# Expert-weight remainders computed within the last passes, the expert program of TensorE written out tile by tile, and the transposed scores taken four strips at a time

### What does this kernel compute?

```python
x = x + _L0_conv_ref(_gn(x), ...)             # windowed attention on (8, 192, 16, 16)
t = _to_tokens(x)                             # 8 batches x 256 tokens x 192
t = t + _L1_attn_ref(_ln_t(t), ...)           # 12 heads of 16, over the 256 tokens of a batch
t = t + _L1_ffn_ref(_ln_t(t), ...)            # 8 experts, the best 2 for each token

def _L1_ffn_ref(x, gate_w, gate_bank, up_bank, down_bank):
    probs = softmax(einsum('btd,ed->bte', x, gate_w))
    selected_probs, selected_idx = top_k(probs, 2)      # then scaled to a sum of 1
    a = einsum('btd,edh->bteh', x, gate_bank)           # d = 192, h = 384
    u = einsum('btd,edh->bteh', x, up_bank)
    y_all = einsum('bteh,ehd->bted', silu(a) * u, down_bank)
    ...                                                 # the two selected, weighted and summed
```

### What does the change do?

The remainders of the first 128 input rows (`wide_rest`) move into the last two passes and take the place in `w_gu_r[:, e, 0]`; the second chunk with its remainder gets a tile of its own, `last_r`, whose copy by ScalarE comes at the end of the pass with layers 1 and 2, and whose remainder by VectorE acts on 64 partitions in place of 128. Three of the eight `last_parts` stay behind the passes. TensorE's expert loop becomes straight code for each tile, with the next tile's expert number loaded ahead of `down`. In the passes `scores_t_1` takes four strips together in place of two and two.

```diff
@@ ScalarE
-                if on == [2]:
+                if 1 in on and 0 not in on:
                     act.wait_ge(s_wf, 16 * 2 * E)
                     rounded(E - LATE, E)
+                    for e in range(E):
+                        nc.scalar.activation(last_r[:, e], w_gu[:, e, 1], ACT.Copy).then_inc(s_last_hi, 1)
             passes(act, run)
-            for e in range(E):
-                act.wait_ge(s_wide_lo, e + 1)
-                nc.scalar.activation(w_gu_r[:, e, 0], w_gu[:, e, 1], ACT.Copy).then_inc(s_last_hi, 1)
@@ TensorE
                 def scores_t_1(first, last):
-                    for j0 in range(first, last, 2):
-                        both = (j0, j0 + 1)
-                        for j in both:
...
+                    four = range(first, last)
+                    for j in four:
+                        take(RING_BANK[("st", j, 1)], ("st", j), 1)
+                    for t in range(BT):
+                        for k, part in enumerate((k_hi, k_lo)):
+                            for j in four:
+                                g, rows = strip(j)
+                                nc.tensor.matmul(...)
+                        for j in four:
...
-                            (0, tile_hi, wide_lo[:, bass.ds(e, 1)]), (1, tile_hi, w_gu_r[:, bass.ds(e, 1), 1]),
-                            (1, tile_lo, w_gu_r[:, bass.ds(e, 1), 1]))]
+                            (0, tile_hi, w_gu_r[:, bass.ds(e, 1), 0]), (1, tile_hi, last_r[:, bass.ds(e, 1)]),
+                            (1, tile_lo, last_r[:, bass.ds(e, 1)]))]
...
-            with pe.Fori(0, NT // 2) as i:
-                before = None
-                for j, s in ((2 * i + 1, 1), (2 * i + 2, 0)):
-                    e = expert(j)
-                    gate_or_up(j, s, e, 0)
-                    hidden_t(j - 1, 1 - s)
-                    rows_t(j + 1, 1 - s, i + 2)
-                    gate_or_up(j, s, e, 1)
-                    if before is None:
-                        before = expert(j - 1)
-                    down(j - 1, 1 - s, before)
-                    before = e
+            next_e = expert(1)
+            before = e
+            for j in range(1, NT):
+                s, e = j % 2, next_e
+                gate_or_up(j, s, e, 0)
+                hidden_t(j - 1, 1 - s)
+                rows_t(j + 1, 1 - s, (j + 1) // 2 + 1)
+                gate_or_up(j, s, e, 1)
+                if j + 1 < NT:
+                    next_e = expert(j + 1)
+                down(j - 1, 1 - s, before)
+                before = e
@@ VectorE
+            def wide_rest(first, last):
+                for e in range(first, last):
+                    dve.wait_ge(s_wide_hi, e + 1)
+                    nc.vector.tensor_tensor(w_gu_r[:, e, 0], w_gu[:, e, 0], wide_hi[:, e], ALU.subtract).then_inc(s_last, 1)
+            def last_parts(first, last):
+                for e in range(first, last):
+                    dve.wait_ge(s_last_hi, e + 1)
+                    nc.vector.tensor_tensor(last_r[CR:P, e], w_gu[CR:P, e, 1], last_r[CR:P, e],
+                                            ALU.subtract).then_inc(s_last, 1)
+            MIXED = 5
...
+                if on == [2]:
+                    wide_rest(E - 1, E)
+                    last_parts(0, 1)
                 if 2 in on:
                     residual(1, "ob", batch[2], 2)
...
                     layer_norm(1, batch[2])
+                if on == [2]:
+                    last_parts(1, MIXED)
...
+                if 1 in on and 0 not in on:
+                    wide_rest(0, E - LATE)
...
+                if 1 in on and 0 not in on:
+                    wide_rest(E - LATE, E - 1)
                 if 1 in on:
                     normalised(1)
...
-            wide_rest(0)
-            wide_rest(1)
-            for e in range(2, E):
-                wide_rest(e)
-                last_parts(e - 2)
-            last_parts(E - 2)
-            last_parts(E - 1)
+            last_parts(MIXED, E)
             dve.wait_ge(s_meta_ps, 4)
             step(7, nc.vector.tensor_copy(share[:], bank[4][:, 0:SLOTS]))
```

More of the change, by code:

```diff
@@ L198, in program @@
         arena = sb("arena", [P, 2 * N_GATE], F32R)
-        wide_hi, wide_lo = (arena[:, k * N_GATE:(k + 1) * N_GATE].rearrange("p (e n) -> p e n", e=E) for k in range(2))
+        wide_hi, last_r = (arena[:, k * N_GATE:(k + 1) * N_GATE].rearrange("p (e n) -> p e n", e=E) for k in range(2))
         used = [0]
@@ L349, in program @@
         s_wide_hi = sem("s_wide_hi")
-        s_wide_lo = sem("s_wide_lo")
         s_last_hi = sem("s_last_hi")
@@ L930, in scores_t_1 @@
                 def scores_t_1(first, last):
-                    for j0 in range(first, last, 2):
-                        both = (j0, j0 + 1)
-                        for j in both:
-                            r = RING_BANK[("st", j, 1)]
[L936 to L951, removed]
@@ new lines, in scores_t_1 @@
+                    four = range(first, last)
+                    assert last - first == STRIPS
+                    for j in four:
[4 more added lines that the diff above has]
+                                g, rows = strip(j)
+                                nc.tensor.matmul(ps[RING_BANK[("st", j, 1)]][:, t * HW:(t + 1) * HW],
+                                                 part[rows, g, t * P:(t + 1) * P], q_part[rows, g, :],
+                                                 start=(k == 0), stop=False, skip_group_check=True)
+                        for j in four:
+                            g, rows = strip(j)
+                            r = RING_BANK[("st", j, 1)]
+                            mm = nc.tensor.matmul(ps[r][:, t * HW:(t + 1) * HW],
+                                                  ident_b[rows, rows.start + g:rows.start + g + 1].to_broadcast([32, P]),
+                                                  shift[1][rows, :], start=False, stop=True, skip_group_check=True)
+                            if t == BT - 1:
+                                mm.then_inc(filled[r], 1)
@@ L1217, in _ @@
             pe.wait_ge(s_wf, 16 * 2 * E)
-            pe.wait_ge(s_last, E)
+            pe.wait_ge(s_last, 2 * E)
             rows_t(0, 0, 1)
@@ L1223, in _ @@
             gate_or_up(0, 0, e, 1)
-            with pe.Fori(0, NT // 2) as i:
-                before = None
-                for j, s in ((2 * i + 1, 1), (2 * i + 2, 0)):
-                    e = expert(j)
-                    gate_or_up(j, s, e, 0)
-                    hidden_t(j - 1, 1 - s)
-                    rows_t(j + 1, 1 - s, i + 2)
-                    gate_or_up(j, s, e, 1)
-                    if before is None:
-                        before = expert(j - 1)
-                    down(j - 1, 1 - s, before)
-                    before = e
+            next_e = expert(1)
[10 more added lines that the diff above has]
+                before = e
             hidden_t(NT - 1, 0)
-            down(NT - 1, 0, expert(NT - 1))
+            down(NT - 1, 0, before)
         @block.vector
```

### What does the profiler show before the change?

One profiled execution on the slowest core, in us unless ns is written; L12 is line 12 of the kernel. 1 busy time (PEld: TensorE's weight loads), 2 busy tenths in 40 slices (PEclk: granted clock), 3 DMA queues, 4 the chain that ended last, 5 costly groups with the idle time before them and its releaser, 6 DMA issues.

```text
span 550.8 us, 13823 instructions
## 1 busy us (share of the span) xinstructions
PE 455.9 (83%) x4739; PEld 361.7 (66%) x4740; DVE 354.1 (64%) x958; ACT 185.7 (34%) x392; POOL 188.3 (34%) x158
## 2 busy tenths in 40 slices
PE   4977999999999999999998977300599999999990
PEld 2845767677677766777766654300588898888880
DVE  6676686888887888888886644383245544554450
ACT  3332244262352532624425152231122333233320
POOL 5541000013040120220401202084366776676742
PEclk9998899999999999999997756555699999999995
DMA  7961000100000001000011300100133334333431
GB/s 187 374 250 72 1 1 2 36 3 15 19 0 14 19 0 33 0 15 19 0 36 52 137 19 3 33 1 10 39 60 58 61 65 67 57 61 65 67 48 15
DMA packets 20126, 27.73 MB, mean 50 GB/s; under 512 B 5594, under 2 KB 16314, under 8 KB 19970
## 3 DMA queue, kind: packets, MB, share of 16 engines
q0 software_dynamic: 8560, 9.12, 10.2%
q1 hardware_dynamic: 11106, 15.89, 8.8%
q10 hardware_dynamic: 432, 2.36, 1.1%
HBM read 19.46 MB, written 7.90 MB: 50 GB/s over the span
## 4 chain that ended last, share of the span: by engine, by line
PE 65%; DVE 14%; ACT 5%; issue 5%; DMA 4%; POOL 3%; ACTq 0%; SPq 0%; POOLq 0%; DVEq 0%
PE bank L1196 10%; PE bank L866 6%; PE bank L853 6%; PE bank L1041 5%; PE bank L959 4%; PE bank L941 4%; PE bank L926 3%; PE bank L1019 3%; PE bank L1212 3%; DVE top L1481 3%; POOL lists L742 3%; PE bank L895 3%; PE bank L1205 2%; ACT soft L572 2%; DMA out<-soft 2%
## 5 line engine op out<-in xcount | busy, mean ns | idle before, releaser
L724 POOL TENSOR_TENSOR ln_rstd<-ln_var,half 128x2 f32<-128x2 f32 x16 | 11.3, 709 | 199.3 <-DVE ln_var L1397 191.0
L765 POOL DMA_INDIRECT out<-soft x39 | 61.6, 1579 | 37.0 <-SPq L496 17.0
L1481 DVE TENSOR_REDUCE top<-bank 128x2 f32<-128x512 f32 x96 | 61.0, 684 | 14.8 <-PE bank L926 14.7
L742 POOL DMA_INDIRECT lists<-entry,place_u x32 | 45.6, 1426 | 61.3 <-DVE place_u L1471 54.0
L1634 DVE TENSOR_TENSOR tile_lo<-bank,tile_hi 128x256 fp32r<-128x256 f32 x40 | 17.0, 425 | 74.1 <-ACT tile_hi L661 74.1
L572 ACT ACTIVATE soft<-bank 128x512 f32<-128x512 f32 x96 | 49.6, 602 | 26.7 <-PE bank L947 26.6
L671 ACT ACTIVATE soft<-bank 128x384 f32<-128x384 f32 x39 | 19.2, 492 | 96.7 <-PE bank L1205 96.7
L758 POOL DMA_INDIRECT soft<-rows,soft x40 | 39.4, 984 | 26.6 <-issue 11.0
L1212 PE MATMUL bank<-w_d,soft 128*128 x234 | 44.6, 327 | 0.7 <-ACT soft L671 0.7
L1196 PE MATMUL bank<-arena,tile_hi 128*128 x156 | 40.8, 343 | 0.0
L1212 PEld LDWEIGHTS bank<-w_d,soft 128*128 128x128 f32 x234 | 39.3, 189 | 1.2 <-issue 1.2
(11 more groups left out here) (190 smaller groups left out, 984.8 us busy)
## 6 DMA issues: line engine op xcount, KB each, us to landing
w_gu<-in_w_gu SPq DMA_DIRECT2D x5, 768.0 KB
w_d<-in_w_d SPq DMA_DIRECT2D x8, 288.0 KB
w_gu<-in_w_gu ACTq DMA_DIRECT2D x3, 768.0 KB
xt<-in_xt SPq DMA_DIRECT2D x1, 1536.0 KB, 13.8
out<-xt SPq DMA_DIRECT2D x8, 192.0 KB
rows<-normed SPq DMA_DIRECT2D x8, 192.0 KB, 2.0
w_gu<-in_xc SPq DMA_DIRECT2D x1, 1344.0 KB, 11.0
w_d<-in_w SPq DMA_DIRECT2D x1, 960.0 KB, 14.9
```

The lines of the kernel that those rows point to most:

```text
L742: nc.gpsimd.indirect_dma_start(list_dram, bass.IndirectOffsetOnAxis(ap=place_u[:, t, k:k + 1], axis=0), entry[:, t, k, :], None).then_inc( ...
L765: nc.gpsimd.indirect_dma_start(out, bass.IndirectOffsetOnAxis(ap=row_u[:, j:j + 1], axis=0), y[:, j % 2, :], None, compute_op=ALU.add).the ...
L1481: nc.vector.tensor_reduce(top[1][:, :, j], ps[r][:].rearrange("p (t m) -> p t m", t=BT), AX.X, ALU.max).then_inc(freed[r], 1)
```

### How long did it take before?

| | before |
|---|---|
| time, median of 3 runs | 551.24 us (550.81 to 551.95) |
| profiled execution, its own time | 552.63 us |
| its span in the trace | 550.8 us |
| TensorE (matmul) busy | 455.9 us, 83% |
| VectorE busy | 354.1 us, 64% |
| ScalarE busy | 185.7 us, 34% |
| GpSimd busy | 188.3 us, 34% |
| mean granted TensorE clock | 0.903 |

### What happened to the run time?

The edit saved 3.7% of the run time.

The changed kernel takes 531.34 us (median of 4 runs, 530.25 to 532.65) against 551.6 us before (median of 4 runs, 550.81 to 553.65). The ratio is 0.9628, with a 95% interval from 0.9594 to 0.9663. The predicted time was 533 us, with a range from 526 to 541.

The account below looks back on a forecast made before the run. It took the list writes to bound the stage between passes and tiles, and TensorE the expert tiles. 551.2 - 11.8 (held write) - 5 (loop) - 2 (strips) + 1 (moved remainders) = 533.4 us; predicted 533, from 526 to 541.

Parts of the forecast that it names:

- The held write: Between passes and expert tiles: VectorE's remainder run holds GpSimd's third list write; three remainders left there save 11.8 us.
- The remainders in the passes: Last two passes: thirteen moved remainders fill idle VectorE places; delayed list writes and norm may cost 1 us.
- The loop: Expert tiles: TensorE stands 0.31 us about every second tile at the loop's turn, 5.6 us; straight code saves 5.
- the strongest way to slower: Expert tiles: straight code waits 0.6 us for instructions at each of 39 tiles, adding 23 us, 562 us; slower 0.03.
- The four strips: Passes: four strips at once may save 0.2 to 0.6 us in each of 24 score groups; 2 us counted.
- the give-back that the prediction feared: Passes: four banks must be free first and exponentials take 2.06 us a group, so much saving returns as waits.

### Why was the prediction near, and where its steps missed?

**Main cause.** The 20.3 us have two causes of nearly equal size. A list write of GpSimd was held for 14.2 us beyond its 0.96 by VectorE's run of remainders, and moving thirteen of the sixteen remainders away freed it; the stage between passes and tiles became 11.3 us shorter. And in its loop TensorE's weight loads stood idle ahead of nearly every expert tile (37 places); with the loop alone put back into the changed kernel the time was 541.52 us, 10.2 more than the 531.34 of the change and 10.1 less than the 551.6 before. No run moved the remainders by themselves; beside them this kernel had only the four strips, which bring nothing by a run of their own.

**The held write.** The prediction read the 15.12 us of the third list write as VectorE's run holding GpSimd up, and counted 11.8 us for a run cut from sixteen operations to three. That VectorE's run was what held the write is shown: with eight operations more at the end of the run in the kernel before, and nothing else changed, the write took 22.07 us, ended 0.83 us behind the run as it had before, and the time rose to 560.42 us. The 11.8 us nearly came out, but by another way than the prediction's, and partly by luck: it let the third write still wait for the end of the run, at 365.1 us, with the fourth behind it. With the third write ahead of VectorE's run and only the fourth across it, the writes were issued 13.0 us earlier (365.21 in place of 378.19); 2.2 us of this went back, since the four, now close together, took 7.07 us from the end of the last one's issue to the read-back in place of 4.85. These two misses, 1.2 us more and 2.2 us less than forecast, partly cancel.

What the prediction did not see is that the overlap by itself does not cost 14 us. With a wait added to VectorE's program that was met at once, the same run began 0.16 us before the same write, and the write took 1.61 us; the time was 542.91 us. The count that this wait is for, added by itself, changed nothing: 15.12 us for the write, 551.71 for the kernel. In the changed kernel too a write beside three such operations took only 1.71 us. All these writes ended 0.83 to 0.84 us behind the end of one of VectorE's operations: where they were let in early, behind the one during which they began or the next, with the following operation already running; in the kernel before, behind the last of sixteen, so that no gap between these let GpSimd in. Moving the remainders was thus not needed for most of this gain, but what freed the write without it is not understood and can't be relied on. The Trainium skill, "SBUF — State Buffer", section "Who interferes with whom", says that a VectorE instruction with two SBUF inputs contends with a GpSimd instruction that reads SBUF; the traces agree, with 1.43 to 1.71 us for a write beside them and 0.96 alone. The same page, in "SBUF: two separate sides", has a DMA issued by GpSimd beside a VectorE copy blocked until the end of the VectorE instruction and about 115 ns more; here, beside two-input operations, the hold went over sixteen and then twenty-four instructions in a row and the write ended 0.83 us behind the last, and the measurement decides.

**The remainders in the passes.** The prediction allowed 1 us for the thirteen that moved. The last list places came 0.44 us later, with the four-strip scores in that figure. This is not clear of the noise: in the four traces with the passes of the kernel before they came between 357.57 and 358.93 us, and in the four with the new remainders between 357.55 and 359.64. So no cost of the move is shown.

**The loop, the term that was mis-sized.** The prediction said that TensorE waits 0.31 us at every second tile, 5.6 us in all, for the loop to turn, and counted 5 us; it was 10.2. The loop was the cause, but the idle time of the products, which the prediction read, showed only half of what it cost, and the turn is only part of it. The idle time of products is counted between their modelled ends, and by this model a tile's last product ends 0.30 us behind its last weight load (461.96 and 461.66 us), so that it has 0.31 of 0.60 us at the turn and nothing in the middle of an iteration. The weight loads showed more: 14.8 us in 37 places ahead of the gate products, 0.60 us where the loop turns and 0.19 us in the middle of an iteration. With straight code there are none in these places, and 3.7 us in 12 places ahead of the down products, where the loop had 1.2. TensorE's queue held these instructions for the expert numbers in the kernel before (count, then min, median and max in ns):

```profile
L1185 PEldq FUSED_REGOPS  x97: 42/151/170, 391.1 to 535.7; - x97
L1185 PEldq TENSOR_LOAD <-slot_expert x59: 296/301/495, 390.5 to 535.4; - x59
...
L1224 PEldq COMPARE_BRANCH  x19: 76/208/213, 402.4 to 534.0; - x19
```

and in the changed kernel:

```profile
L1181 PEldq TENSOR_LOAD <-slot_expert x39: 295/316/493, 379.7 to 507.0; - x39
L1181 PEldq FUSED_REGOPS  x39: 151/151/170, 380.2 to 507.4; - x39
```

The kernel before also has these, for the values that the waits compare with:

```profile
L430 PEldq ALU_OP  x76: 32/32/36, 394.2 to 531.3; - x76
```

The loop loads three numbers for two tiles where straight code loads two, computes the places in the list that straight code knows, and makes those 76 computations, which straight code has none of. Which of these makes up the 0.19 and the 0.60 was not tried one by one. The read-ahead is not shown to bring any of it: straight code with each number loaded right ahead of its use took 532.77 us, 1.4 more than the change, with intervals that overlap. The Trainium skill, "Advanced Engine Details and Errata", section "Control Flow Timing", puts a compare-and-branch at about 108 ns; this loop's took 208 in the median, and neither is enough for the 0.60.

**The straight code's fetch.** The prediction named a wait of 0.6 us at each tile for instructions as the strongest way to slower. It did not come: the transfers of the instruction queue grew from 17 to 25 (0.28 to 0.41 MB), and the weight loads' waits on issue fell to 3.7 us in 12 places. Most of these are not waits for instructions either: in straight code without the read-ahead a single one of 0.9 us was left there.

**The four strips.** The prediction counted 2 us for them; they brought none. With two strips put back into the changed kernel the time was 531.48 us. The mechanism was there, since a group of 24 products fell from 1.28 to 0.92 us, and so was the give-back that the prediction feared: ScalarE's copy of the values, behind its exponentials, starts at 265.60 us in both kernels, TensorE waited for that copy 1.03 us in place of 0.68, and the pass stayed at 35.8 us.

**The sum.** The loop gave 5.2 us more than counted and the strips 2 less; the held write and the passes were each within 0.6 of their terms, the first of them partly by luck, as said above. In the tiles alone the gain was 11.4 us, of which 1.1 went back behind them, where the additions to the output wait for one another. The misses offset each other in part, and the forecast came out 1.7 us above the measured time; the nearness of the total does not bear out each term.

### What carries over to other kernels?

Where an indirect DMA of GpSimd takes many times what its neighbours take, look at what VectorE does beside it, and see whether its end follows the end of a run of two-input operations; lengthening that run is a cheap test. For idle time of a pipelined TensorE, read the weight loads' waits on issue beside those of the products, tile by tile, since the products' modelled ends can hide half of it: here they showed 5.6 of 10.2 us. And shortening an engine's work pays nothing where the next engine in the chain ends at the same time as before.

### What did the runs show of the hardware that was not expected?

A hold of GpSimd by VectorE can last a whole run of back-to-back operations, 15.12 us for sixteen and 22.07 for twenty-four, or one operation, with nothing else different than a count in GpSimd's program, which alone changes nothing, and a wait for it in VectorE's program that was already met. However long the hold, the write ended 0.83 to 0.84 us behind the end of an operation of VectorE; alone it takes 0.96. So nearly all of it comes after the hold, and the next operations of VectorE, where there were any, did not slow that part.

A semaphore increment in GpSimd's program behind indirect DMAs does not wait until they are issued. In the kernel in which VectorE was made to wait for such a count it was done at 359.7 us, with the fourth write starting at 363.07; in the kernel with the count alone, at 361.0 us, with the fourth write starting at 377.93. This is the row of the first:

```profile
L747 POOLq EVENT_SEMAPHORE  x1: 17/17/17, 359.7 to 359.7; - x1
```
